# Row maxima placed through a buffer in memory and found 12 steps ahead; two first subtractions of each embedding pass moved to VectorE

**Trace summary.** One profiled execution on the slowest core, in us unless ns is written; L12 is line 12 of the kernel. 1 busy time (PEld: TensorE's weight loads), 2 busy tenths in 40 slices (PEclk: granted clock), 3 DMA queues, 4 the chain that ended last, 5 costly groups with the idle time before them and its releaser, 6 DMA issues.

```text
span 1103.4 us, 29479 instructions
## 1 busy us (share of the span) xinstructions
PE 991.6 (90%) x12048; PEld 516.6 (47%) x12048; DVE 907.9 (82%) x1802; ACT 784.0 (71%) x1504; POOL 216.8 (20%) x323
## 2 busy tenths in 40 slices
PE   0486766877999999999999999999999998999998
PEld 0375655613344344344343444333343433678876
DVE  3666877896898889989889889888899874898874
ACT  1547677535888788787778778778787887766763
POOL 7568774462000000000000000000000001111100
PEclk9987877867999999999999999999999999999999
DMA  3122947425332242252243234234330041253101
GB/s 77 64 90 77 217 115 191 146 96 88 62 78 41 55 86 41 44 93 46 43 85 55 42 74 66 45 62 64 56 61 15 24 117 59 89 181 109 33 27 39
DMA packets 81981, 84.15 MB, mean 76 GB/s; under 512 B 24049, under 2 KB 59190, under 8 KB 81846
## 3 DMA queue, kind: packets, MB, share of 16 engines
q1 hardware_dynamic: 79798, 78.07, 32.2%
q0 software_dynamic: 2048, 4.20, 1.5%
HBM read 47.73 MB, written 34.08 MB: 74 GB/s over the span
## 4 chain that ended last, share of the span: by engine, by line
PE 61%; SPq 6%; DVE 4%; DMA 2%; issue 1%; ACT 1%; DVEq 0%; ACTq 0%
PE psS L1285 16%; PE psM L1265 15%; PE psO L1299 15%; SPq L1151 6%; PE psS L1360 5%; DVE b_neg_max L1554 3%; PE psS L1373 3%; DMA qs<-mpart_t 2%; PE psO L1373 2%; PE psM L1337 1%; ACT prob L1502 1%; PE psM L1318 1%; PE psM L1328 1%; PE psO L1318 0%; PE psO L143 0%
## 5 line engine op out<-in xcount | busy, mean ns | idle before, releaser
L1502 ACT ACTIVATE prob<-psS 128x512 f32<-128x512 f32 x1024 | 529.0, 604 | 148.7 <-PE psS L1285 148.7
L1554 DVE TENSOR_REDUCE b_neg_max<-psM 128x1 f32<-128x1024 f32 x486 | 571.9, 1218 | 69.3 <-PE psM L1265 66.2
L1285 PE MATMUL psS<-qs,ks 99*32 99x512 bf16 x4096 | 401.8, 382 | 16.9 <-PEq L1091 6.4
L1265 PE MATMUL psM<-ks,qs 96*32 96x512 bf16 x3888 | 385.3, 381 | 0.2
L1299 PE MATMUL psO<-prob,vs 128*17 128x512 f32 x2048 | 265.8, 592 | 0.2 <-ACT prob L1502 0.2
L1285 PEld LDWEIGHTS psS<-qs,ks 99*32 99x32 bf16 x4096 | 111.4, 96 | 217.6 <-ACT prob L1502 103.7
L1265 PEld LDWEIGHTS psM<-ks,qs 96*32 96x32 bf16 x3888 | 107.6, 97 | 139.1 <-DVE b_neg_max L1554 61.3
L1118 POOL CAST mpart<-b_neg_max 128x16 bf16<-128x16 f32 x31 | 6.1, 197 | 608.6 <-DVE b_neg_max L1554 605.7
L1299 PEld LDWEIGHTS psO<-prob,vs 128*17 128x17 f32 x2048 | 58.3, 98 | 53.1 <-ACT prob L1502 1.1
L1476 ACT ACTIVATE prob<-psS,b_sb 128x512 f32<-128x512 f32 x64 | 43.9, 687 | 44.7 <-PE psS L1360 44.7
L345 POOL DMA_INDIRECT emb<-in_table,idx x64 | 65.7, 1026 | 19.8 <-issue 14.6
(11 more groups left out here) (149 smaller groups left out, 1054.5 us busy)
## 6 DMA issues: line engine op xcount, KB each, us to landing
qk_parts<-qk_part SPq DMA_DIRECT2D x48, 256.0 KB, 2.6
qs<-qk_parts SPq DMA_DIRECT2D x192, 64.0 KB, 3.6
ks<-qk_parts SPq DMA_DIRECT2D x96, 128.0 KB, 4.2
o_cols<-ot SPq DMA_DIRECT2D x32, 256.0 KB, 4.3
qs<-mpart_t SPq DMA_DIRECT2D x384, 1.0 KB, 1.7
v_rows<-vrow SPq DMA_DIRECT2D x16, 272.0 KB, 2.4
vs<-v_rows SPq DMA_DIRECT2D x8, 544.0 KB, 6.2
h_rows<-h SPq DMA_DIRECT2D x16, 256.0 KB, 5.1
```

Source lines behind the costliest of these rows:

```text
L1265: last = nc.tensor.matmul(psM[count % MRING][q * HP:(q + 1) * HP, n, :], qs[buf][0:DATA_ROWS, half, hh, at + q * HP:at + (q + 1) * HP], ks ...
L1285: last = nc.tensor.matmul(psS[unit % SRING][q * HP:(q + 1) * HP, :], ks[buf][0:ROWS, GH * gb + hh, tile * P + q * HP:tile * P + (q + 1) * HP],
L1502: nc.scalar.activation(prob[step % PRING][:, hh, :], psS[unit % SRING][:, :], ACT.Exp).then_inc(score_free, 1)
L1554: nc.vector.tensor_reduce(neg_max[e % 2][:, unit:unit + 1], psM[count % MRING][:, :, :], AX.XY, ALU.max, negate=True).then_inc(max_free, 1)
```

**Starting point.**

| what | value |
|---|---|
| time, median of 3 runs (lowest to highest) | 1108.06 us (1106.75 to 1108.24) |
| profiled execution: its time, its span | 1105.2 us, 1103.4 us |
| PE busy | 991.6 us (90%) |
| DVE busy | 907.9 us (82%) |
| ACT busy | 784.0 us (71%) |
| POOL busy | 216.8 us (20%) |
| embedding phase | about 0 to 254 us of the span |
| attention phase | about 256 to 905 us |
| issues of `qs<-mpart_t`, KB each, median issue to landing | 384, 1.0 KB, 1.7 us |

**Computes.**

```python
fine_emb = fine_embed_w[location_ids]
cluster_dist = softmax(loc_to_cluster_w.T[location_ids] + loc_to_cluster_b)
h = concatenate([fine_emb, cluster_dist @ coarse_embed_w])
# attention, B batches of N = 1024 tokens, H = 8 heads of d = 16
q = _ln(silu(xn) @ w_q + b_q, g_q, be_q) * inner ** (-0.5)
k = _ln(silu(xn) @ w_k + b_k, g_k, be_k)
v = silu(xn) @ w_v + b_v
w = softmax(einsum('bhid,bhjd->bhij', qh, kh))
o = einsum('bhij,bhjd->bhid', w, vh)
```

**Modification.** Placing a set of maxima was 12 DMAs from SBUF to SBUF (3 parts x 4 groups of 32 partitions); it is now one store of `mpart_t` into a DRAM buffer `max_rows`, a wait for it, and 3 DMAs from there into `qs`. LEAD goes from 13 to 12 steps, so that the embedding phase finds 24 units instead of 26 and the attention phase turns each set one step later. In the first three embedding passes, `subtract_part0` of chunks 0 and 1 is done by VectorE in place of GpSimd; in the last pass, and for chunks 2 and 3, GpSimd still does it.

```diff
--- before.py
+++ after.py
@@ -61,11 +61,11 @@
 BIAS_ROWS = (PARTS - 1) * HP + 1
 STEPS = HALVES * TOKT
 PAIR = 2 * GROUPS * STEPS
-LEAD = TOKT + 5
+LEAD = TOKT + 4
 MRING = 2
 HTILES = TOKT // HALVES
 M_STEP = MAXES // TOKT
-PLACES = PARTS * (P // HP)
+PLACES = PARTS
 SPLITS = 4
 FIRST_UNITS = LEAD * M_STEP
 SINGLE = 8
@@ -78,6 +78,7 @@
     h_rows = nc.dram_tensor("h_rows", (ITERS, WAYS, P, TILES * DIM), F32).ap()
     o_cols = nc.dram_tensor("o_cols", (BATCH, GROUPS, P, SEQ), F32).ap()
     inv_l = nc.dram_tensor("inv_l", (BATCH * HEADS, SEQ), F32).ap()
+    max_rows = nc.dram_tensor("max_rows", (2, P, (PARTS + 1) * MAXES), BF16).ap()
 
     ctx = ExitStack()
     with ctx:
@@ -119,9 +120,9 @@
         maxima = {"neg_max": [keep(f"b_neg_max{i}", [P, MAXES]) for i in range(2)],
                   "mrest": [keep(f"mrest{i}", [P, MAXES]) for i in range(2)],
                   "mpart": [keep(f"mpart{i}", [P, PARTS + 1, MAXES], BF16) for i in range(2)],
-                  "mpart_t": [keep(f"mpart_t{i}", [P, (PARTS + 1) * MAXES // HP, HP], BF16) for i in range(2)],
+                  "rows": max_rows, "mpart_t": [keep(f"mpart_t{i}", [P, (PARTS + 1) * MAXES // HP, HP], BF16) for i in range(2)],
                   "max_loaded": [ctx.enter_context(nc.semaphore(f"b_max_loaded{i}")) for i in range(2)]}
-        for name in ("max_scored", "max_free", "split", "max_t_done"):
+        for name in ("max_scored", "max_free", "split", "max_t_done", "max_stored"):
             maxima[name] = ctx.enter_context(nc.semaphore("b_" + name))
 
         stacks = {"loaded": [[ctx.enter_context(nc.semaphore(f"b_loaded{i}_{g}")) for g in range(GROUPS)] for i in range(2)],
@@ -256,6 +257,7 @@
         neg_max_b, mrest, mpart, mpart_t = (maxima[name][0] for name in ("neg_max", "mrest", "mpart", "mpart_t"))
         max_scored, max_free, split = maxima["max_scored"], maxima["max_free"], maxima["split"]
         max_t_done, max_loaded = maxima["max_t_done"], maxima["max_loaded"]
+        max_stored, max_rows = maxima["max_stored"], maxima["rows"]
         ones_set = sem("ones_set")
         gain_scaled = sem("gain_scaled")
         bias_split = sem("bias_split")
@@ -298,6 +300,7 @@
         qk_scaled = sem("qk_scaled")
         part0_done = sem("part0_done")
         rest1_done = sem("rest1_done")
+        first_rest_done = sem("first_rest_done")
         part1_done = sem("part1_done")
         part2_done = sem("part2_done")
 
@@ -410,9 +413,8 @@
                     root_back(it, 3)
                     if it < 2:
                         regather(*later.pop(0))
-                    if not last:
-                        subtract_part0(it, 0)
-                    subtract_part0(it, 1)
+                    if last:
+                        subtract_part0(it, 1)
                     if it == 0:
                         regather(*later.pop(0))
                     subtract_part0(it, 2)
@@ -499,6 +501,10 @@
                     nc.vector.tensor_tensor(qk[w][:, :, :, :].rearrange("p t a n -> p (t a) n"), projected(w),
                                             rs3[w][:, :].unsqueeze(2).to_broadcast([P, 2 * TILES, DIM]),
                                             ALU.mult).then_inc(qk_normed, 1)
+
+                def subtract_part0(r, w):
+                    dve.wait_ge(part0_done, use(r, w))
+                    nc.vector.tensor_tensor(rest[w], full[w][:, :, :], part[0][w][:, :, :], ALU.subtract).then_inc(first_rest_done, 1)
 
                 def subtract_part1(r, w):
                     dve.wait_ge(part1_done, use(r, w))
@@ -589,8 +595,12 @@
                         coarse_half(it + 1, 3)
                         stats_front(it + 1, (0, 1))
                         stats_front(it + 1, (2, 3))
+                    if not last:
+                        subtract_part0(it, 0)
                     stats_back(it, 2)
                     aggregate_back(it, 2)
+                    if not last:
+                        subtract_part0(it, 1)
                     if not last:
                         silu(it + 1, 0)
                         silu(it + 1, 1)
@@ -671,7 +681,12 @@
                     nc.scalar.activation(part[0][w][:, :, :], full[w][:, :, :], ACT.Copy).then_inc(part0_done, 1)
 
                 def round_rest(r, w):
-                    act.wait_ge(rest1_done, use(r, w))
+                    if r == ITERS - 1:
+                        act.wait_ge(rest1_done, r * SLOTS + w + 1)
+                    elif w < SLOTS:
+                        act.wait_ge(first_rest_done, r * SLOTS + w + 1)
+                    else:
+                        act.wait_ge(rest1_done, r * SLOTS + w - SLOTS + 1)
                     nc.scalar.activation(part[1][w][:, :, :], rest[w], ACT.Copy).then_inc(part1_done, 1)
 
                 for w in range(WAYS):
@@ -909,12 +924,13 @@
                         load_values(sp, 0, v_rows, stacks["vs"], stacks["v_loaded"][0])
                 def place_first():
                     sp.wait_ge(max_t_done, 3)
-                    for a in range(P // HP):
-                        for n in range(PARTS):
-                            dst = stacks["qs"][DATA_ROWS + n:DATA_ROWS + n + 1, 0, 0:GH, :]
-                            dst = dst.rearrange("o h (t a r) -> o a (h t) r", a=P // HP, r=HP)[:, a, :, :]
-                            row = a * HP + n * MAXES % HP
-                            sp.dma_start(dst, mpart_t[row:row + MAXES, n * MAXES // HP, :]).then_inc(max_loaded[0], 16)
+                    sp.dma_start(max_rows[0], mpart_t[:, :, :].rearrange("p b r -> p (b r)")).then_inc(max_stored, 16)
+                    sp.wait_ge(max_stored, 16)
+                    for n in range(PARTS):
+                        row, col = n * MAXES % HP, n * MAXES // HP * HP
+                        piece = max_rows[0].rearrange("(a j) c -> j a c", j=HP)[row:row + MAXES, :, col:col + HP]
+                        dst = stacks["qs"][DATA_ROWS + n:DATA_ROWS + n + 1, 0, 0:GH, :]
+                        sp.dma_start(dst.rearrange("o h (t a r) -> o (h t) a r", a=P // HP, r=HP), piece).then_inc(max_loaded[0], 16)
 
                 store_parts(ITERS - 1, 2)
                 place_first()
@@ -1142,13 +1159,16 @@
 
                     buf, gb, half = e // (GROUPS * HALVES) % 2, e // HALVES % GROUPS, e % HALVES
                     sp.wait_ge(max_t_done, p * SETS + e + 3)
-                    for a in range(P // HP):
-                        for n in range(PARTS):
-                            dst = qs[buf][DATA_ROWS + n:DATA_ROWS + n + 1, half, GH * gb:GH * (gb + 1), :]
-                            dst = dst.rearrange("o h (t a r) -> o a (h t) r", a=P // HP, r=HP)[:, a, :, :]
-
-                            row = a * HP + n * MAXES % HP
-                            sp.dma_start(dst, mpart_t[e % 2][row:row + MAXES, n * MAXES // HP, :]).then_inc(max_loaded[e % 2], 16)
+                    done = p * SETS + e
+                    if done >= 2:
+                        sp.wait_ge(max_loaded[e % 2], done // 2 * 16 * PLACES)
+                    sp.dma_start(max_rows[e % 2], mpart_t[e % 2][:, :, :].rearrange("p b r -> p (b r)")).then_inc(max_stored, 16)
+                    sp.wait_ge(max_stored, (done + 1) * 16)
+                    for n in range(PARTS):
+                        row, col = n * MAXES % HP, n * MAXES // HP * HP
+                        src = max_rows[e % 2].rearrange("(a j) c -> j a c", j=HP)[row:row + MAXES, :, col:col + HP]
+                        dst = qs[buf][DATA_ROWS + n:DATA_ROWS + n + 1, half, GH * gb:GH * (gb + 1), :]
+                        sp.dma_start(dst.rearrange("o h (t a r) -> o (h t) a r", a=P // HP, r=HP), src).then_inc(max_loaded[e % 2], 16)
 
                 def store(p, half):
                     sp.wait_ge(out_free, p * (PAIR // TOKT) + half + 2)
```

**Predicted.** The prediction took the attention phase to be bound by TensorE, with only its gaps to win. Boundaries 5, embedding end 3.3, one more maxima step -0.2 and passes 3 summed to 11 us, so 1097 us, range 1090 to 1105.

**Effect.** New time over old: 0.9824, so faster.

| | before | changed |
|---|---|---|
| time, median (lowest to highest) | 1108.15 us (1106.75 to 1111.96), 4 runs | 1089.23 us (1087.40 to 1091.44), 4 runs |
| ratio, 95% interval | 1 | 0.9824 (0.9803 to 0.9844) |
| span of the profiled execution | 1103.4 us | 1085.5 us |

The change made the kernel 1.8% faster, 18.9 us. The prediction was 1097 us with a range of 1090 to 1105.

The account below looks back on a forecast made before the run.

Parts of the forecast that it names:

- The step that failed: Embedding passes: VectorE subtracts in about 1.2 us, partly in idle time, sparing ScalarE's 6.72 us wait; 3 us won in three passes.
- The end of the embedding phase: SyncE's last queue: one store, its landing and three issues take about 4.2 us instead of 7.55; phase ends 3.3 us sooner.
- the two maxima units no longer found there: End of the embedding phase: these units had ended before SyncE's queue, so dropping them was counted as no gain.
- The set boundaries: Attention phase: TensorE's waits for placed maxima, 0.2 us at each of 31 boundaries, 6 us, of which about 5 go.
- one more step with maxima: Attention phase: one more step carries maxima, costing 0.2 us.
- the 6.9 us that it has: Set boundary: time left for placing after turning one step later; new path forecast at 5 to 6 us, margin about 1.
- The strongest way to a slower kernel: Placing legs land in 3 us instead of 1.7, missing 31 boundaries by about 1 us; VectorE's work cancels the rest: 1120 us.
- The sum: Whole kernel: 5 + 3.3 - 0.2 + 3 = 11 us won, so 1097 us.

**Why the prediction was right in its side and short in its size.**

**Main cause.** The gain comes in nearly equal halves from the two parts of the change, and the half that was forecast far too small is the one in the embedding passes, where VectorE makes the first subtraction of chunks 0 and 1: 8.4 of the 17.9 us of span. With this part alone the kernel took 1100.31 us beside 1108.19 us, and with the new placing alone 1099.28 us.

The subtraction part pays twice. ScalarE no longer stands about 7 us in passes 0 and 1 for GpSimd, and GpSimd, with two subtractions fewer, holds up VectorE's own operations on SBUF for less time. Without the second, little is won. With only chunk 0 moved, ScalarE's wait was gone, but in pass 1 three subtractions of GpSimd in a row stretched a 0.42 us addition of VectorE to 5.05 us and the kernel took 1105.77 us. With only ScalarE's order changed, four in a row stretched it to 6.98 us and the kernel took 1111.96 us. When GpSimd's subtractions were kept away from that addition, and nothing else was changed against the kernel with chunk 0 moved, it took 0.89 us.

**The step that failed.** The prediction said that VectorE's own chain would get up to 2.4 us longer in each pass by the two subtractions of 1.2 us, and so counted only 3 us won in three passes. Measured were 4.06, 2.81 and 1.62 us, 8.4 us in all. Two things were wrong in it.

- The two subtractions of VectorE (1.2 us each) fell into time in which it stood idle. In pass 0 the first began at 82.69, and the statistics behind it at 83.83 instead of 83.59. VectorE then stands for gathered data ahead of its last addition to the logits, 4.57 and 4.20 us in passes 0 and 1 of the kernel before, and such a wait could have taken in 2.4 us anyway. It reached that wait at 96.52 instead of 96.15 in pass 0, and the addition began 0.44 us late (101.16 against 100.72), not 2.4 us, as the data came later. The hold works the other way too: a 128x4 operation of GpSimd took 0.93 us instead of 0.20 beside VectorE's first subtraction, and the last gather was issued at 98.56 instead of 98.19.
- The hold of GpSimd's subtractions on VectorE was left out, though the trace of the kernel before showed it: an addition of 128x256 took 2.93 us in pass 0 and 2.96 us in pass 1, where its median is 0.42 us. In the changed kernel it took 0.43 and 1.12 us. In pass 2 an operation of 128x512 fell from 2.53 to 0.69 us, and these 1.84 us account for the whole gain of that pass (1.62 us).

The gain of passes 0 and 1 can be split along VectorE's work, from ScalarE's first scaling of chunk 0 in a pass to the same in the next. Arriving at the last addition to the logits cost +0.37 us in pass 0 (from a start at +0.07 to +0.44) and +0.45 us in pass 1 (from -3.99 to -3.54). By the addition's end 2.50 and 1.84 us were won. From there to the next statistics, mostly VectorE's wait for ScalarE (1.82 and 1.83 us before, none after), it was 1.93 and 1.41 us. The sums are 4.06 and 2.80 us. Behind those statistics the two kernels take the same time to the next pass's scaling (18.77 us in both, then 16.15 and 16.14), so TensorE and its clock had no share in the gain of these passes. This is a split of one chain and not a price list: in pass 0 before, an addition without the hold would only have waited longer for ScalarE.

**The end of the embedding phase: right.** The prediction gave 3.3 us because SyncE's queue, with 12 issues that took 7.55 us together, ended last. Measured: 3.44 us; the queue's part fell from 7.55 to 4.08 us, against 4.2 forecast. That the two maxima units no longer found there are worth nothing was right too: with the placing through memory and 13 steps ahead the kernel took 1098.36 us, with 12 steps 1099.28 us.

**The set boundaries: right in kind, a little small.** Forecast were 5 us less the 0.2 us for one more step with maxima. The 5 us rest on a loss of 0.2 us at each of 31 boundaries, which was an assumption: the one boundary that was read lost 0.44 us, and the waits of the weight loads summed to 21.9 us over 23 boundaries. So that the size came near is in part luck. In the profiled executions the attention phase fell by 6.35 us (653.70 to 647.35). The new path took about 4.8 us of the 6.9 us that it has, where 5 to 6 were forecast, as one store landed in 1.4 us. In five traces with the old placing, each of another kernel, the phase took 651.7 to 658.4 us, and 647.4 to 647.6 us in three with the new one. So the old placing cost 4 to 11 us by the trace, and 5 was at the low end. In the two longest phases, part of it was one boundary 2.9 or 3.1 us late with a lower clock behind it. The strongest way to a slower kernel, two legs of 3 us each, did not come: the medians were 1.4 and 2.1 us, and TensorE waited for placed rows at no boundary of the changed kernel.

**The sum.** 3 + 3.3 + 4.8 = 11 us were forecast and 8.4 + 3.4 + 6.35 - 0.3 = 17.9 us of span measured. Of the 6.8 us missing, 5.4 lie in the passes and 1.5 at the boundaries.

**What stays open.** After the first of two subtractions in a row, VectorE's addition got through in the changed kernel: GpSimd's first ended at 147.01, the addition at 147.28, and the second subtraction took 2.31 us instead of 2.12. So did the 128x512 operation in pass 2 of the kernel before, which ended at 191.72 between a subtraction that ended at 191.18 and one that ended at 193.71. In pass 1 of the kernel before, and with three and with four in a row, the addition had to wait for all of them. The traces do not say what decides this. Also, no run took GpSimd's hold away and left ScalarE's wait for chunk 0 in place, so the worth of the hold by itself is known from the traces and not from a time.

**What to carry to other kernels.**

Where GpSimd and VectorE both work on SBUF, look for small VectorE operations of unusual length that end just after a GpSimd instruction: the cost stands in their duration and in no list of waits. An engine that waits in its own order can be the very thing that spaces another engine's work out. So before one such wait is filled, ask what will then run back to back, and beside what. And for many tiny transfers with a deadline count the issues first: here twelve of 0.6 to 0.7 us lost to one store and three loads, although data now went through memory and a wait was added.

**What the runs showed of the hardware.**

- One VectorE instruction of 0.42 us (128x256 f32, both inputs in SBUF) took 2.96, 5.05 and 6.98 us beside 2, 3 and 4 GpSimd subtractions of 128x1024 f32 in a row (4.20, 6.29 and 8.38 us), and each time ended about 0.3 us after the last. A 128x8 `tensor_scalar` took 2.02 us instead of 0.17, a 128x512 `scalar_tensor_tensor` 2.53 instead of 0.69. The other way round, a 128x4 operation of GpSimd took 0.93 us instead of 0.20 beside a VectorE subtraction of 1.23 us.
- A store of 16 KB to memory landed in a median of 1.4 us and a load of 4 KB from it into one partition in 2.1 us, while a 1 KB transfer within SBUF took 1.7 us: the way through memory cost the 1.4 us of the store and 0.4 us more in the landing of a load.
- The same pass of the embedding phase took 32.5 to 32.6 us with a mean granted TensorE clock of 0.93 in its first 20 us (five traces), and 33.4, 35.0 and 35.6 us with 0.81, 0.76 and 0.76 (three traces).
